# Writing out the search rounds and the expert pipeline of a one-core ViT block as straight code

## The chip, the cores and the metric

The kernel runs on one core of a Trainium2 chip. The metric is the device time of one execution in microseconds (us). Three executions of the kernel before took 1120.83, 1122.74 and 1123.12 us, median 1122.74. The engines are TensorE (PE in the profile; its weight loads are PEld), VectorE (DVE), ScalarE (ACT), GpSimd (POOL) and SyncE (SP), each with a program of its own; they meet by semaphores.

## The reference, cut to what matters

Three stages, 64 images of 169 tokens with 128 channels, 10816 tokens in all, everything in float32:

```
h = tokens(x)                        # shifted patches, norm, 8x8 convolution
h = layernorm(h + attention(h))      # 8 heads, per image
# experts, over all 10816 tokens
probs = softmax(h @ Wr, axis=0)      # over the tokens, for each of 8 experts
vals, idx = top_k(probs.T, 1024)     # 1024 tokens for each expert
y = gelu(h[idx] @ W1 + b1) @ W2 + b2 # 128 -> 512 -> 128
ffn = zeros.at[idx].add(vals * y)    # scatter-add
out = layernorm(h + ffn)
```

## The kernel before, in words

The program has two parts. `tower_tokens` computes tokens and attention image by image. Its pipeline is already straight code on PE, ACT, DVE and POOL; only SP has a loop there. It writes the rows of h (`h_rows`) and the router's logits to memory.

`experts` is what the change touches. It goes through these stages:

1. The logits are read back and exponentiated (`pr`), go through memory once more and come back as 128 partitions of 676 values (`pe_`), 16 partitions for each expert. Each float is split into two 16-bit halves, `key`.
2. The threshold search finds for every expert the value that 1024 tokens reach. It has 15 rounds in base 4: `HI_ROUNDS` = 7 on the high halves and `LO_ROUNDS` = 8 on the low ones (`low`). One round is the function `search` (L1189 to L1200): DVE counts three candidates (`count`, L1186, tile `ge`); PE adds the counts over the 16 partitions of an expert with one matmul (`totals`, L1003, tile `bI`); DVE picks the step (L1194, tile `junk`, result `inc`), forms the next candidates (L1197, `cand`) and moves the base (L1200, `base`). The rounds are a strict chain between DVE and PE. Round 0 is written out on DVE (L1202). Rounds 1 to 6 are a hardware loop (`dve.Fori`, L1203), rounds 7 to 14 another one (L1215). PE has a loop over rounds 0 to 6 (L1005) and one over the low rounds (L1008). Between the two parts DVE writes `halves` and `low` and does one count more (L1207 to L1214).
3. From the thresholds DVE builds tables and a one-hot matrix, PE turns them into row numbers, and DVE writes these as `idx`.
4. The experts. `pipeline` (L843) calls a body for every expert e = -1 to 8, with e = 2q + p. Bodies -1, 0, 1, 6, 7 and 8 are written out. Bodies 2 to 5 are one hardware loop with two turns of two bodies (L849). The same function makes the programs of PE, ACT, DVE and POOL. In a body POOL issues eight gathers (L950, `xg` from `h_rows`, 128 rows each) for the next expert and eight scatter-adds (L970, `yw` into `acc_rows`), in groups of four. PE turns the gathered rows (L1045), runs layer 1 (L1056) and layer 2 (L1066); DVE copies (L1284), adds the bias (L1292, `yb`) and weighs the rows (L1306, `yw`); for a later expert it makes one-hot rows (L1249 and L1251, tiles `oh0` and `oh`) and row numbers (L1278).
5. After the last scatter the rows are loaded, normed and stored.

The order on each engine is that of the code; no scheduler moves anything. Inside a hardware loop the loop variable is in a register, so each wait for a semaphore against a value that grows with the round, and each address that depends on it, is worked out at run time.

Of the kernel before, what the change touches and what calls it, by code (L numbers as in the profile page):

```python
# [29 lines left out]
NEXP, FF, CAP = 8, 512, 1024  # L30
# [661 lines left out]
def experts(nc, ctx, A, h2_dram, lg_dram, e_dram, acc_dram, out):  # L692


    def sb(name, shape, dt=F32):
        return ctx.enter_context(nc.sbuf_tensor(name, shape, dt))

    def sem(name):
        return ctx.enter_context(nc.semaphore(name))
# [4 lines left out]
    HI_ROUNDS, LO_ROUNDS = 7, 8  # L704
    ROUNDS = HI_ROUNDS + LO_ROUNDS
# [29 lines left out]
    key = sb("key", [128, 2, CHUNK], U16)  # L735
# [64 lines left out]
    s_cand = sem("s_cand")  # L800
# [37 lines left out]
    def w(eng, s, v):  # L838
        if isinstance(v, int) and v <= 0:
            return  # L840
        eng.wait_ge(s, v)

    def pipeline(eng, body):  # L843


        body(-1, 1)
        for p in range(2):
            body(0, p)
        with eng.Fori(1, NEXP // 2 - 1) as q:  # L849
            for p in range(2):  # L850
                body(q, p)
        for p in range(2):
            body(NEXP // 2 - 1, p)
        body(NEXP // 2, 0)

    def stages(q, p, u):

# [73 lines left out]
    def _(pool):  # L931
# [23 lines left out]
        def body(q, p):  # L955
            e = 2 * q + p
            for u in range(2):
# [5 lines left out]
                if second:  # L963
# [11 lines left out]
                    if u == 0 and index:  # L975
                        gather(q, p, 1)

        pipeline(pool, body)
        for n in range(NCH):
            pool.wait_ge(s_f6, 3 * n + 3)  # L980
# [9 lines left out]
    def _(pe):  # L990
# [9 lines left out]
        def totals(i, n):  # L1000

            pe.wait_ge(s_cnt, i + 1)
            mm(bI[0][:, 0:n], blk[:], cnt[:, 0:n], start=True, stop=True).then_inc(s_sum, 1)  # L1003

        with pe.Fori(0, HI_ROUNDS) as i:  # L1005
            totals(i, 3)
        totals(HI_ROUNDS, 1)
        with pe.Fori(HI_ROUNDS + 1, ROUNDS + 1) as i:  # L1008
            totals(i, 3)

        pe.wait_ge(s_thr, 1)
        mm(bX[0:R, 0:2 * NEXP], ones[:], halves[:].rearrange("p a e -> p (a e)"), start=True, stop=True).then_inc(s_tld, 1)
# [8 lines left out]
        def body(q, p):  # L1021
# [49 lines left out]
            for u in range(2):  # L1071
# [5 lines left out]
                for k in range(4):  # L1077
# [6 lines left out]
                    if turn and k == 2:  # L1084
                        turned(u)

        pipeline(pe, body)

    @block.scalar
    def _(act):  # L1090
# [5 lines left out]
        def body(q, p):  # L1096
# [20 lines left out]
            for u in range(2):  # L1117
# [5 lines left out]
                for k in range(4):  # L1123
                    if first:
                        gelu(u, k)
                    if index and k < 2:
                        tables(2 + k)

        pipeline(act, body)
        for n in range(NCH):  # L1130
            act.wait_ge(s_fn, n + 1)
# [5 lines left out]
    def _(dve):  # L1137
# [3 lines left out]
        def link(ins):  # L1141

            done[0] += 1
            ins.then_inc(s_d, 1)
            dve.wait_ge(s_d, done[0])
# [37 lines left out]
        def count(keys, n):  # L1183

            for j in range(n):
                ins = V.tensor_scalar(ge[:, j, :], keys, cand[:, j:j + 1], 0.0, ALU.is_ge, ALU.add, accum_out=cnt[:, j:j + 1])  # L1186
            ins.then_inc(s_cnt, 1)

        def search(i, r, keys):  # L1189

            dve.wait_ge(s_cand, r)
            count(keys, 3)
            dve.wait_ge(s_sum, i + 1)
            V.scalar_tensor_tensor(junk[:], bI[0][:, 0:3], need[:, 0:1], steps[:, bass.ds(r * 6, 3)], ALU.is_ge,  # L1194
                                   ALU.mult, accum_out=inc[:]).then_inc(s_inc, 1)
            dve.wait_ge(s_inc, r + 1)
            V.scalar_tensor_tensor(cand[:], steps[:, bass.ds(r * 6 + 9, 3)], inc[:, 0:1],  # L1197
                                   base[:, 0:1].to_broadcast([128, 3]), ALU.add, ALU.add).then_inc(s_cand, 1)
            dve.wait_ge(s_cand, r + 1)
            V.tensor_tensor(base[:], base[:], inc[:], ALU.add).then_inc(s_base, 1)  # L1200

        search(0, 0, key[:, 1, :])  # L1202
        with dve.Fori(1, HI_ROUNDS) as i:  # L1203
            search(i, i, key[:, 1, :])
        dve.wait_ge(s_base, HI_ROUNDS)

# [5 lines left out]
        V.tensor_scalar(need[:], bI[0][:, 0:1], -1.0, CAP - 0.5, ALU.mult, ALU.add)  # L1212
        V.memset(base[:], 0.0)
        link(V.tensor_copy(cand[:], steps[:, HI_ROUNDS * 6 + 3:HI_ROUNDS * 6 + 6]))  # L1214
        with dve.Fori(HI_ROUNDS, ROUNDS) as i:  # L1215
            search(i + 1, i, low[:])
        dve.wait_ge(s_base, ROUNDS)
        V.tensor_scalar(halves[:, 0, :], owner[:], base[:, 0:1], None, ALU.mult).then_inc(s_thr, 1)
# [237 lines left out]
```

## Time and profile before

| what | value |
|---|---|
| times of three runs | 1120.83, 1122.74, 1123.12 us |
| the profiled execution, its time | 1125.08 us |
| the same, its span (first to last instruction) | 1123.0 us |
| tower, until the logits are back | 0 to 754 us of the span |
| search, 15 rounds | 768 to 838 us |
| tables up to the first gather | 838 to 864 us |
| experts | 864 to 1080 us |
| last norm | 1080 to 1123 us |
| instructions in the tower, 0 to 754 us | PE 9037 matmuls and as many loads, DVE 1371 |
| copy of `h_rows` into `acc_rows` | issued at 764.4 us, 5408 KB, landed after 21.3 us |
| mean granted clock of TensorE | 0.881 of full speed |

The profile is of one execution, 2.34 us longer than the median of the three timed ones, of which 2.08 us lie outside its span. Times in the rows are counted from the start of the span. A row of the timeline gives the start, the duration, the engine, the line of the kernel, the operation, and in brackets how long the engine had been idle before it and what ended that. An instruction with an accumulator shows a second short record (`DVE_READ_ACCUMULATOR`), which lies inside the first and ends it. "issue" is idle time for which the profile shows no releaser. Register, branch and wait instructions have no rows: they are seen as gaps only.

### The profile page before, as it was taken

To read this page: it belongs to the slowest core of one execution; us is meant where nothing else is said; L and a number is where in the kernel's file an instruction comes from. 1 tells how busy PE (TensorE), PEld (TensorE's weight loads), DVE (VectorE), ACT (ScalarE), POOL (GpSimd) and SP (SyncE) were. 2 spreads that over 40 slices of the span, in tenths; PEclk is the share of its full clock that TensorE was granted. 3 is DMA by queue.
4 is the path that set the end of the run, shared out by engine and by line. 5 is a ranking of instruction groups with operands and counts; after the bars stand their busy time and mean duration, and the time that the engine had idled before them with its cause. 6 is when DMAs were issued, how large, how long until landed. Compare 5 with 4: busy or idle time off the path is not lost. (4 is left out here: it accounts for less than half of the span.)

```text
span 1123.0 us, 27431 instructions
## 1 busy us (share of the span) xinstructions
PE 882.7 (79%) x9913; PEld 705.4 (63%) x9913; DVE 707.3 (63%) x2106; ACT 436.8 (39%) x1066; POOL 519.8 (46%) x754
## 2 busy tenths in 40 slices
PE   5899999999999999999999999731112887778700
PEld 4677887778787887887887887520112665556500
DVE  4367777777777777777777776526776544333236
ACT  0144545545545545545445455410000433222217
POOL 3434444444444445445445443000001588888757
PEclk8599999999999999999999999955555999898955
DMA  6000010010011011001000000037000144333365
GB/s 227 1 2 12 12 54 20 9 51 26 9 49 28 9 40 38 9 23 54 8 12 12 9 12 11 9 85 254 0 0 7 36 73 65 61 61 59 36 182 232
DMA packets 55664, 53.21 MB, mean 47 GB/s; under 512 B 18815, under 2 KB 50496, under 8 KB 55288
## 3 DMA queue, kind: packets, MB, share of 16 engines
q1 hardware_dynamic: 44280, 43.17, 12.7%
q0 software_dynamic: 11264, 8.40, 5.7%
q8 instruction: 80, 1.31, 0.5%
q14 instruction: 40, 0.33, 0.1%
HBM read 35.58 MB, written 21.50 MB: 51 GB/s over the span
## 5 line engine op out<-in xcount | busy, mean ns | idle before, releaser
L497 ACT ACTIVATE pT<-ring 85x680 f32<-85x680 f32 x256 | 187.5, 732 | 315.7 <-PE ring L358 315.6
L614 DVE TENSOR_REDUCE mp<-ring 85x4 f32<-85x676 f32 x256 | 218.8, 855 | 38.0 <-PE ring L353 32.6
L353 PE MATMUL ring<-ks,qs 32*85 32x170 f32 x2048 | 211.6, 323 | 11.1 <-DVE mp L614 4.1
L358 PE MATMUL ring<-qs,ks 32*85 32x170 f32 x2048 | 211.0, 322 | 1.4 <-ACT pT L497 0.8
L353 PEld LDWEIGHTS ring<-ks,qs 32*85 32x85 f32 x2048 | 135.3, 149 | 69.8 <-DVE mp L614 35.8
L281 POOL TENSOR_TENSOR gx<-xz,tokpack 128x169 f32<-128x169 f32 x320 | 162.8, 534 | 7.1 <-DMA tokpack<-in_tokpack 7.1
L358 PEld LDWEIGHTS ring<-qs,ks 32*85 32x85 f32 x2048 | 134.9, 149 | 3.1 <-ACT pT L497 1.7
L950 POOL DMA_INDIRECT xg<-h_rows,idx x64 | 64.4, 1006 | 141.8 <-issue 133.8
L377 PE MATMUL bank<-gx,tokpack 128*128 128x170 f32 x640 | 119.1, 318 | 0.3 <-issue 0.3
L970 POOL DMA_INDIRECT acc_rows<-yw,sidx x64 | 102.1, 1595 | 23.0 <-issue 17.7
L293 POOL TENSOR_TENSOR rs<-ve,mhalf 85x2 f32<-85x2 f32 x64 | 44.3, 692 | 143.4 <-DVE ve L631 143.4
L286 POOL TENSOR_TENSOR sq<-yT 128x170 f32<-128x170 f32 x64 | 30.0, 469 | 171.0 <-DVE yT L681 171.0
L377 PEld LDWEIGHTS bank<-gx,tokpack 128*128 128x128 f32 x640 | 101.1, 198 | 0.7 <-issue 0.5
L370 PE MATMUL bank<-pT,va 85*32 85x170 f32 (+1 forms) x2048 | 89.7, 316 | 0.0
L1107 ACT ACTIVATE hT<-bH,b1e 128x512 f32<-128x512 f32 x64 | 44.0, 687 | 115.3 <-PE bH L1056 114.7
L1066 PEld LDWEIGHTS bO<-w,hT 128*128 128x128 f32 x512 | 70.4, 201 | 26.4 <-issue 26.3
L622 DVE STREAM_TRANSPOSE oU<-bank 128x384 f32<-128x384 f32 x64 | 37.3, 583 | 73.7 <-PE bank L370 73.7
L298 POOL TENSOR_TENSOR rs<-ve,mhalf 85x2 f32<-85x2 f32 x64 | 46.5, 727 | 79.0 <-DVE ve L656 79.0
L1056 PE MATMUL bH<-xgT,w 128*128 128x512 f32 x128 | 71.7, 644 | 1.0 <-DVE xgT L1284 1.0
L1066 PE MATMUL bO<-w,hT 128*128 128x128 f32 x512 | 70.3, 284 | 0.0
L370 PEld LDWEIGHTS bank<-pT,va 85*32 85x32 f32 (+1 forms) x2048 | 60.9, 111 | 8.3 <-issue 0.2
L1114 ACT ACTIVATE tabs<-bI 128x418 f32<-128x418 f32 x32 | 16.6, 519 | 124.0 <-PE bI L1031 123.9
(194 smaller groups left out, 1666.5 us busy)
## 6 DMA issues: line engine op xcount, KB each, us to landing
xz<-in_xz SPq DMA_DIRECT2D x64, 182.5 KB, 3.8
acc_rows<-h_rows SPq DMA_DIRECT2D x1, 5408.0 KB, 21.3
w<-in_W SPq DMA_DIRECT2D x16, 256.0 KB, 3.5
fin<-acc_rows SPq DMA_DIRECT2D x4, 896.0 KB, 9.7
out_tokens<-fin SPq DMA_DIRECT2D x4, 896.0 KB, 3.5
h_rows<-h SPq DMA_DIRECT2D x64, 42.5 KB
h_rows<-h SPq DMA_DIRECT2D x64, 42.0 KB
tokpack<-in_tokpack SPq DMA_DIRECT2D x1, 1165.0 KB, 7.7
```

The lines of the kernel that those rows point to most:

```text
L281: ins = G.tensor_tensor(out[:, v], src, gm[:, v], ALU.mult)
L298: G.tensor_tensor(rs[:], ve[:], mhalf[0:HT, 0:2], ALU.pow).then_inc(s_rs, 1)
L353: plain = mm(ring[0:HT, u, t * TP:t * TP + TP], qs[rows, (r + 3) % 4, G, half(t)], ks[rows, (r + 3) % 4, G, :], start=True, stop=True)
L358: turned = mm(ring[0:HT, 2 + u, t * TP:t * TP + TP], ks[rows, (r + 2) % 4, G, half(t)], qs[rows, (r + 2) % 4, G, :], start=True, stop=True)
L370: ins = mm(b5[32 * h:32 * h + 32, G * 192:G * 192 + TP], va[0:n, (r + 1) % 4, k, 2 * h + G, :], pT[0:n, (r + 1) % 2, G, h, k, :], start=(k ...
L377: ins = mm(b4[:, 0:TP], wt[:, v, :], gx[:, (r + 6) % 2, v, :], start=(v == 0), stop=(v == VER - 1))
L497: activation(pT[:, r % 2, G, h:h + 2].rearrange("p h t c -> p h (t c)"), ring[0:HT, 2:4, 0:2 * TP], ACT.Exp).then_inc(s_e, 1)
L614: V.tensor_reduce(mp[:, :, G, at:at + 33:32].rearrange("p t h -> p h t"), ring[0:HT, 0:2, 0:2 * TP].rearrange("p h (t c) -> p h t c", t=2) ...
L950: nc.gpsimd.indirect_dma_start(out=xg[:, 1 - p, k, :], out_offset=None, in_=h2_dram, in_offset=bass.IndirectOffsetOnAxis(ap=idx[:, 1 - p, ...
L970: nc.gpsimd.indirect_dma_start(out=acc_dram, in_=yw[:, 1 - u, k, :], in_offset=None, out_offset=bass.IndirectOffsetOnAxis(ap=sidx[:, 1 - u ...
L1056: mm(bH[f % 3][:], w1[:, p, f * 128:(f + 1) * 128], xgT[:, u, :], start=True, stop=True).then_inc(s_h, 1)
L1066: ins = mm(bO[1 - u][:, k * E:(k + 1) * E], hT[:, 1 - u, f, k * 128:(k + 1) * 128], w2[:, par, f, :], start=(f == 0), stop=(f == 3))
```

## The change

All loops of `experts` but those of SyncE are written out by Python's own `for`. In the search all rounds are now calls with a whole number, on DVE and on PE. In the pipeline all ten bodies are such calls, on PE, ACT, DVE and POOL. The helper `w` leaves out the wait of the first round, which is for a value of 0. The same operations run on the same tiles in the same order. `tower_tokens`, SyncE's program and the arithmetic are as before.

```
     def pipeline(eng, body):
-        body(-1, 1)
-        for p in range(2):
-            body(0, p)
-        with eng.Fori(1, NEXP // 2 - 1) as q:
-            for p in range(2):
-                body(q, p)
-        for p in range(2):
-            body(NEXP // 2 - 1, p)
-        body(NEXP // 2, 0)
+        for e in range(-1, NEXP + 1):
+            body(e // 2, e % 2)
...
-        with pe.Fori(0, HI_ROUNDS) as i:
-            totals(i, 3)
-        totals(HI_ROUNDS, 1)
-        with pe.Fori(HI_ROUNDS + 1, ROUNDS + 1) as i:
-            totals(i, 3)
+        for i in range(ROUNDS + 1):
+            totals(i, 1 if i == HI_ROUNDS else 3)
...
-            dve.wait_ge(s_cand, r)
+            w(dve, s_cand, r)
             count(keys, 3)
...
-        search(0, 0, key[:, 1, :])
-        with dve.Fori(1, HI_ROUNDS) as i:
+        for i in range(HI_ROUNDS):
             search(i, i, key[:, 1, :])
...
-        with dve.Fori(HI_ROUNDS, ROUNDS) as i:
+        for i in range(HI_ROUNDS, ROUNDS):
             search(i + 1, i, low[:])
```

On DVE, one round of the search inside the loop over the low halves, before. `ge`, `junk`, `cand` and `base` are the steps named above; the two last rows are the loop's end, and what stands in brackets is the wait that the instruction carries:

```order
L1186 TENSOR_SCALAR ge,cnt<-low,cand 128x676 [waits s_cand]
L1186 TENSOR_SCALAR ge,cnt<-low,cand 128x676 x2
L1193 REGISTER_ALU
L1194 ISA [waits s_count_sum]
L1194 SCALAR_TENSOR_TENSOR junk,inc<-bI,need,steps 128x3
L1196 REGISTER_ALU
L1197 ISA [waits s_inc]
L1197 SCALAR_TENSOR_TENSOR cand<-steps,inc,base 128x3
L1200 TENSOR_TENSOR base<-base,inc 128x1 [waits s_cand]
L1215 REGISTER_ALU
L1215 COMPARE_AND_BRANCH
```

The same round after the change:

```order
L1176 TENSOR_SCALAR ge,cnt<-low,cand 128x676 [waits s_cand]
L1176 TENSOR_SCALAR ge,cnt<-low,cand 128x676 x2
L1184 SCALAR_TENSOR_TENSOR junk,inc<-bI,need,steps 128x3 [waits s_count_sum]
L1187 SCALAR_TENSOR_TENSOR cand<-steps,inc,base 128x3 [waits s_inc]
L1190 TENSOR_TENSOR base<-base,inc 128x1 [waits s_cand]
```

The six instructions for registers, for separate waits and for the branch are gone; the waits now sit on the instructions that need them. The lines are ten lower because the file is shorter.

On POOL, from the last scatters of body 1 to the first ones of body 2, where the loop of the experts began, before:

```order
L970 DMA acc_rows<-yw,sidx 10816x128 [waits s_scattered1,s_y_weighted,s_scattered0]
L970 DMA acc_rows<-yw,sidx 10816x128 x3
L849 UNCONDITIONAL_BRANCH
L849 ISA
L841 REGISTER_ALU [waits s_idx]
L950 DMA xg<-h_rows,idx 128x128 [waits s_xg_turned]
L950 DMA xg<-h_rows,idx 128x128 x3
L970 DMA acc_rows<-yw,sidx 10816x128 [waits s_y_weighted]
```

After:

```order
L963 DMA acc_rows<-yw,sidx 10816x128 [waits s_scattered1,s_y_weighted,s_scattered0]
L963 DMA acc_rows<-yw,sidx 10816x128 x3
L943 DMA xg<-h_rows,idx 128x128 [waits s_idx,s_xg_turned]
L943 DMA xg<-h_rows,idx 128x128 x3
L963 DMA acc_rows<-yw,sidx 10816x128 [waits s_y_weighted]
```

Three instructions between the groups are gone; gathers and scatters stand in the same order.

## Rows read from the trace of the kernel before

**Rows 1.** Windows: length; PE, PEld, DVE, ACT, POOL busy (count); clock; DMA share; GB/s.

```profile
768.00:838.00 70.00, 9.78 (x34) 8.39 (x34) 50.69 (x159) 0.00 (x0) 0.00 (x0) 0.50 0.21 70
864.00:1080.00 216.00, 156.19 (x816) 118.51 (x816) 77.84 (x314) 59.81 (x101) 166.47 (x128) 0.88 0.35 54
```

**Rows 2.** Timeline of round 0, written out: start, duration, engine, line, operation.

```profile
767.85 0.92 DVE L1186 TENSOR_SCALAR_CACHE_REDUCE ge<-key,cand 128x676 uint16<-128x676 uint16 x1
...
770.50 0.58 PE L1003 MATMUL bI<-cnt,blk 128*128 128x3 f32 x2 [10.96 <-DVE ge L1186]
771.12 0.22 DVE L1194 SCALAR_TENSOR_TENSOR junk<-bI,need,steps 128x3 f32<-128x3 f32 x1 [0.68 <-PE bI L1003]
...
771.39 0.22 DVE L1197 SCALAR_TENSOR_TENSOR cand<-steps,inc,base 128x3 f32<-128x3 f32 x1
771.65 0.16 DVE L1200 TENSOR_TENSOR base<-base,inc 128x1 f32<-128x1 f32 x1
771.86 0.92 DVE L1186 TENSOR_SCALAR_CACHE_REDUCE ge<-key,cand 128x676 uint16<-128x676 uint16 x1
```

**Rows 3.** Timeline of rounds 5 and 6, in the first loop, and its end.

```profile
789.48 0.92 DVE L1186 TENSOR_SCALAR_CACHE_REDUCE ge<-key,cand 128x676 uint16<-128x676 uint16 x1 [0.22 <-issue]
...
792.87 0.22 DVE L1194 SCALAR_TENSOR_TENSOR junk<-bI,need,steps 128x3 f32<-128x3 f32 x1 [0.79 <-PE bI L1003]
...
793.24 0.22 DVE L1197 SCALAR_TENSOR_TENSOR cand<-steps,inc,base 128x3 f32<-128x3 f32 x1
...
793.87 0.92 DVE L1186 TENSOR_SCALAR_CACHE_REDUCE ge<-key,cand 128x676 uint16<-128x676 uint16 x1 [0.22 <-issue]
...
797.89 0.16 DVE L1200 TENSOR_TENSOR base<-base,inc 128x1 f32<-128x1 f32 x1
...
798.09 0.23 DVE L1207 TENSOR_SCALAR halves<-owner,base 128x8 f32<-128x8 f32 x1
```

**Rows 4.** Timeline of the second loop, rounds 7 to 14: entry, two points, end.

```profile
800.93 0.16 DVE L1214 COPY cand<-steps 128x3 f32<-128x3 f32 x1
...
801.31 0.92 DVE L1186 TENSOR_SCALAR_CACHE_REDUCE ge<-low,cand 128x676 uint16<-128x676 uint16 x1 [0.22 <-DVE cand L1214]
...
804.70 0.22 DVE L1194 SCALAR_TENSOR_TENSOR junk<-bI,need,steps 128x3 f32<-128x3 f32 x1 [0.79 <-PE bI L1003]
...
805.35 0.22 DVE L1197 SCALAR_TENSOR_TENSOR cand<-steps,inc,base 128x3 f32<-128x3 f32 x1
...
819.64 0.92 DVE L1186 TENSOR_SCALAR_CACHE_REDUCE ge<-low,cand 128x676 uint16<-128x676 uint16 x1 [0.31 <-issue]
...
837.34 0.23 DVE L1218 TENSOR_SCALAR halves<-owner,base 128x8 f32<-128x8 f32 x1
```

**Rows 5.** Timeline of DVE, body -1: an instruction whose wait is long over.

```profile
862.83 0.17 DVE L1278 TENSOR_TENSOR idx<-loc,tabs 128x8 uint32<-128x8 f32 x1
862.92 0.75 DVE L1249 TENSOR_SCALAR oh<-slots,start 104x1024 f32<-104x1024 f32 x1
```

**Rows 6.** Timeline of POOL: first gathers of bodies 2 and 6, first scatter of 7.

```profile
927.48 1.02 POOL L950 DMA_INDIRECT xg<-h_rows,idx  x1 [0.30 <-issue]
...
1029.64 1.02 POOL L950 DMA_INDIRECT xg<-h_rows,idx  x1 [0.30 <-issue]
...
1054.92 1.56 POOL L970 DMA_INDIRECT acc_rows<-yw,sidx  x1 [0.30 <-issue]
```

**Rows 7.** Timeline in body 2: weighted rows, the one-hot, scatters of POOL.

```profile
924.40 0.69 DVE L1306 TENSOR_TENSOR yw<-yb,swgt 128x512 f32<-128x512 f32 x1
925.01 0.75 DVE L1249 TENSOR_SCALAR oh<-slots,start 104x1024 f32<-104x1024 f32 x1
...
925.44 1.74 POOL L970 DMA_INDIRECT acc_rows<-yw,sidx  x1 [0.30 <-DVE yw L1306]
...
932.59 1.62 POOL L970 DMA_INDIRECT acc_rows<-yw,sidx  x1 [0.30 <-issue]
```

**Rows 8.** Waits of PEld in the tower, 60 to 745 us: total, times, longest.

```profile
PEld bank L470 <- issue: 4.8, 16, 1.3
```

## The prediction

> **What bounds the kernel now.** I read four views in this order: the windows by stage, to see which engine a stage waits for; the timeline of DVE and PE in the search; the timeline of POOL against DVE in the experts; and the waits of the tower, to see what straight code costs there.
>
> The windows [rows 1] show two different stages. In the search (768 to 838 us) PE works 9.78 of 70 us and DVE 50.69; POOL and ACT do nothing. No engine is full. It is a chain of fifteen rounds, so every tenth of a microsecond between two of its instructions counts fifteen times. In the experts (864 to 1080 us) POOL is busy 166.47 of 216 us, with 128 DMA instructions, and between two of them lie 0.30 us each time [rows 6, 7]: 128 times 0.30 is 38, together 205 of 216 us. POOL makes descriptors back to back, and the other engines wait for what it fetches.
>
> Round 0 of the search stands outside the loop, rounds 1 to 14 inside one. So the profile has both forms of the same round.
>
> **The search, round by round.** Round 0 [rows 2]: from the first count (767.85) to the matmul (770.50) 2.65 us; to `junk` (771.12) 0.62; to `cand` (771.39) 0.27; to `base` (771.65) 0.26; to the next count (771.86) 0.21. That is 4.01 us. Round 5, in the loop [rows 3], takes 789.48 to 793.87, 4.39 us. From its `junk` to its `cand` are 0.37 instead of 0.27. The listing of the change says why: in the loop the wait stands in an instruction of its own, behind one that works out a register, and the operation comes only after it. In round 0 the wait is part of the operation.
>
> After the change all rounds have the form of round 0, and one thing more. Between `base` and the next count, even at the end of round 0, stood a branch into the loop. It is gone too. What is left is a count whose wait is already over when `base` starts, since `base` waited for the same value. For such a pair there is a row [rows 5]: `idx` starts at 862.83 after a wait of its own, and the next instruction, whose wait was long over, at 862.92, 0.09 us later. So I take 0.09 in place of 0.21. A round is then 2.65 + 0.62 + 0.27 + 0.26 + 0.09 = 3.89 us. The two ends of this cost: 0.21, if the branch was free and the short form of round 0 is all there is to win, and 0.09. I take 0.09, because the rows have it for the same pair of conditions.
>
> The sums, each with a last round that ends at `halves`, which really waits for `base`, 0.20 us after it started [797.89 to 798.09 in rows 3]; that round is 2.65 + 0.62 + 0.27 + 0.26 + 0.20 = 4.00:
>
> - High rounds 0 to 6. Before: 767.85 to 798.09, 30.24 us [rows 2, 3]. After: 6 x 3.89 + 4.00 = 27.34. Gain 2.90.
> - Entry to the low rounds. Before: `cand` at 800.93, first count at 801.31, 0.38 us [rows 4]; a branch stands between. After: as at round 0, where `cand` waits for nothing either and a start follows its 0.16 us by some 0.04, so 0.20. Gain 0.18.
> - Low rounds 7 to 14. Before: 801.31 to 837.34, 36.03 us [rows 4]. After: 7 x 3.89 + 4.00 = 31.23. Gain 4.80.
>
> Together 7.88 us. With 0.21 in place of 0.09 at thirteen places it is 7.88 - 13 x 0.12 = 6.32 us. PE's loops over the same rounds give nothing more: its matmul starts 0.05 to 0.06 us behind the last count in both forms, as its registers are worked out while it waits for DVE. What stands between the two groups of rounds was straight code before. All of the gain lies on the path: DVE has nothing else to do, and up to the first gather each step waits for the one before. The transfer of `h_rows` into `acc_rows`, which POOL needs before its first gather, was issued at 764 us and took 21.3 us (both in the table), so it is no new end.
>
> **The experts.** Bodies 2 to 5 were in the loop. On POOL they took 927.48 to 1029.64, 102.16 us, or 25.54 each; body 6, straight code, took 1029.64 to 1054.92, 25.28 us [rows 6]. The 0.30 us between two DMA instructions is the same in both. So all that a loop can have cost POOL is 4 x 0.26 = 1.04 us. I don't count this as gain, since the rows show what makes up much of it: the last scatter of a body takes 1.74 us when it starts at 925.44 while DVE still runs the one-hot row from 925.01 to 925.76 [rows 7], while the usual one takes 1.56 [rows 6]. Body 6 makes no one-hot row. That cost stays. It depends on how the two engines stand to each other, and this may move by the 0.1 us or so that DVE and PE save on registers: I take -0.2 us for all four bodies, with -1.0 as the one end. The other end: if a gather starts while DVE is in an operation of 0.75 us, it can lose up to that, and at four bodies 4 x 0.75 = 3.0 us at most, less the 0.2 each that they pay now, +2.2.
>
> The instructions for registers that PE, ACT and DVE lose in the experts are hidden: DVE has the weighted rows ready at 925.09 (924.40 + 0.69), and POOL scatters them from 932.59 on [rows 7], so 7.5 us of cover. The gain there is nothing, since POOL has its 16 descriptors' work in each body whatever the others do. Its own register and branch instructions are also hidden behind a DMA instruction that takes 0.94 us or more.
>
> Sum: 7.88 + 0.2 = 8.1 us. The profiled execution took 1125.08 us, so it would take 1117.0; the median of the three is 2.34 us lower, 1122.74, and 8.1 less gives 1114.6.
>
> **What straight code may cost.** The code that DVE runs in the search grows from three short pieces to 15 rounds. The nearest rows on what unread code costs are these. In the tower, which is straight code for 754 us on four engines, the longest wait with no releaser on PEld is 1.3 us, and this line has 16 waits of 4.8 us in all [rows 8]. At the first turn of the second loop `cand` comes 0.65 us after `junk` [rows 4], 0.27 more than in the other turns: that may be new code coming in. I take 0, with one to two stalls of 1.3 us as the bound.
>
> The Trainium skill, Runtime: NRT & Kernel Launch, "Instruction fetch mechanics", says that code comes in blocks of 256 instructions, each fetched ahead while the one before runs, so that passing into the next is mostly hidden, and that a taken branch out of the blocks at hand stalls. The search adds fewer than a hundred instructions to DVE, so by that rule there is at most one more block there, and the tower's rows agree: no wait that repeats with the length of a block stands out in them.
>
> **The rivals.**
>
> A. Only the separate waits go; from `base` to the next count it stays 0.21 us. Gain 6.32, time 1116.4. For it: the only row of exactly this pair [rows 2] has 0.21. Against it: a branch stood in between.
>
> B. Only the branch counts. If the wait in round 0 looked shorter for another reason (the start of the chain), the gain is what stands before the first count of a round: 0.22 us idle in the first loop and 0.31 in the second [rows 3, 4], against 0.05 without a loop [rows 2]. 5 x 0.17 + 7 x 0.26 = 2.7 us, time 1120.0. Against it: the 0.27 between `junk` and `cand` has nothing to do with the start.
>
> The Trainium skill, Advanced Engine Details and Errata, "Control Flow Timing", gives 108 ns for a compare-and-branch; with twelve taken ones an estimate from that page would be 1.3 us and 1121.4. The trace has 0.17 and more at a loop's end, so it goes beyond that figure, since a register is stepped as well.
>
> C. Slower. The mechanism: the written-out rounds stall DVE for instructions once in a round, between `base` and the count, where the loop had them at hand. At the 1.3 us of [rows 8] this is 14 x 1.3 = 18.2 us, less 7.9: +10.3, time 1133. It turns into a loss beyond 7.9 / 14 = 0.56 us a round. Against it: in the tower PE takes 9037 matmuls with their loads in 754 us as straight code, twelve pairs a microsecond, where a round of the search has a dozen instructions in 4 us; its longest such wait is the 1.3 us, once, and 4.8 us over 16 waits is 0.3 each. At 0.3 a round the loss would not be reached.
>
> D. The search wins as forecast, and the experts give some back: gathers fall into DVE's one-hot operations, +2.2 us, time 1117.0 instead of 1114.6.
>
> **How the numbers follow.** Chances: the forecast 0.62, A 0.17, D 0.11, B 0.06, C 0.04. The three before lie within 2.3 us, so a median is good to about 1.2. The forecast's own range is 7.9 + 1.0 + 1.2 below and 6.3 with 1.2 above it, 1112.6 to 1117.6. The range of 8 in 10 takes in A and D, each with a stall of 1.3 us or so on top: up to 1118.6, and from 1112.0. Two runs of this kernel can't be told apart within 0.2%, 2.2 us: below 1120.5 is faster, above 1125.0 slower. A, D and the forecast are faster, B lies at the bound and is split. Faster 0.92, same 0.05, slower 0.03.
>
> **What would show it.** In the profile after: rounds of 3.9 us with `junk` 0.62 behind the matmul, `cand` 0.27 behind `junk`, the next count 0.1 behind `base`; if the last is 0.2, A is right. If `junk` and `cand` keep 0.73 and 0.37, B. If an idle "issue" of half a microsecond or more stands in every round, C. From the first count to the last `halves` it should be 69.5 - 7.9 = 61.6 us. POOL from its first gather to its last scatter should take 215 us as before, 25.3 to 25.5 us a body; D would show as scatters or gathers of 1.7 us and more at the turn of the bodies. The tower should be as it was. The forecast is wrong if the time is over 1118.6 or the search is not shorter by at least 6 us.

## The result, and the profile after

The changed kernel is faster by 0.9%. On one chip its eight runs have a median of 1113.43 us (1107.27 to 1114.73) against 1122.23 us for the kernel before. One run of the kernel before took 1184.35 us, in a second, slower state of the chip; it counts in that median and not in the ratio, which is that of the means of the other runs, 1111.96 and 1122.22 us: 0.9909, with a 95% interval of 0.9886 to 0.9932. The forecast was 1114.6 us, with a range of 1112.0 to 1118.6.

The profiled executions were 1109.62 us (span 1107.6) after and 1125.08 us (span 1123.0) before. They differ by 15.5 us, more than the medians do, so the first question is where each piece of it lies. This table is read from the timelines: the first count of the search, the last `halves`, the first gather and the end of the last scatter on POOL.

| stage | before, us | after, us | difference |
|---|---|---|---|
| up to the first count | 767.85 | 759.99 | -7.86 |
| search, first count to last `halves` | 69.49 | 61.38 | -8.11 |
| tables, to the first gather | 26.75 | 26.69 | -0.06 |
| experts, first gather to end of last scatter | 215.40 | 216.49 | +1.09 |
| the rest of the span | 43.5 | 43.0 | -0.5 |

The search gained what the change promised. The first line is as large, but it lies ahead of everything that was changed; it has a part of its own below.

The windows after, with the columns of [rows 1]. POOL's work in the experts is the same to 0.3 us, and the granted clock of the two stages is the same.

```profile
760.00:822.00 62.00, 9.75 (x34) 8.37 (x34) 49.51 (x159) 0.00 (x0) 0.00 (x0) 0.50 0.22 73
848.00:1064.00 216.00, 157.68 (x816) 119.42 (x816) 77.85 (x314) 59.98 (x101) 166.16 (x128) 0.88 0.34 54
```

The timeline of the first rounds after, with the end of the high rounds and the entry to the low ones. The first six rows answer to [rows 2], the others to [rows 3, 4].

```profile
759.99 0.92 DVE L1176 TENSOR_SCALAR_CACHE_REDUCE ge<-key,cand 128x676 uint16<-128x676 uint16 x1
...
762.65 0.59 PE L996 MATMUL bI<-cnt,blk 128*128 128x3 f32 x2 [11.18 <-DVE ge L1176]
...
763.27 0.22 DVE L1184 SCALAR_TENSOR_TENSOR junk<-bI,need,steps 128x3 f32<-128x3 f32 x1 [0.68 <-PE bI L996]
...
763.54 0.22 DVE L1187 SCALAR_TENSOR_TENSOR cand<-steps,inc,base 128x3 f32<-128x3 f32 x1
763.79 0.16 DVE L1190 TENSOR_TENSOR base<-base,inc 128x1 f32<-128x1 f32 x1
763.87 0.91 DVE L1176 TENSOR_SCALAR_CACHE_REDUCE ge<-key,cand 128x676 uint16<-128x676 uint16 x1
...
787.23 0.23 DVE L1196 TENSOR_SCALAR halves<-owner,base 128x8 f32<-128x8 f32 x1
...
790.07 0.17 DVE L1203 COPY cand<-steps 128x3 f32<-128x3 f32 x1
...
790.27 0.92 DVE L1176 TENSOR_SCALAR_CACHE_REDUCE ge<-low,cand 128x676 uint16<-128x676 uint16 x1
...
821.37 0.23 DVE L1207 TENSOR_SCALAR halves<-owner,base 128x8 f32<-128x8 f32 x1
```

A round goes from 759.99 to 763.87, 3.88 us, and all rounds with another count behind them in their group are 3.87 or 3.88. `junk` comes 0.62 behind the matmul, `cand` 0.27 behind `junk`, `base` 0.25 behind `cand`, and the next count 0.08 behind `base`. The high rounds take 27.24 us, the entry 0.20, the low rounds 31.10.

The groups of instructions of DVE in this stretch show the same by sums. The columns are count, busy time and mean; then the idle time before the group and what ended it. First before, then after:

```profile
L1186 DVE TENSOR_SCALAR_CACHE_REDUCE ge<-low,cand 128x676 uint16<-128x676 uint16 x24 | 20.7, 914 | 2.4 <-issue 2.2 <-DVE cand L1214 0.2
L1186 DVE TENSOR_SCALAR_CACHE_REDUCE ge<-key,cand 128x676 uint16<-128x676 uint16 x22 | 19.1, 915 | 1.2 <-issue 1.1
L1197 DVE SCALAR_TENSOR_TENSOR cand<-steps,inc,base 128x3 f32<-128x3 f32 x15 | 3.3, 222 | 2.0
L1194 DVE SCALAR_TENSOR_TENSOR junk<-bI,need,steps 128x3 f32<-128x3 f32 x15 | 3.3, 221 | 11.7 <-PE bI L1003 11.7
```

```profile
L1176 DVE TENSOR_SCALAR_CACHE_REDUCE ge<-low,cand 128x676 uint16<-128x676 uint16 x24 | 20.7, 912 | 0.0
L1176 DVE TENSOR_SCALAR_CACHE_REDUCE ge<-key,cand 128x676 uint16<-128x676 uint16 x22 | 19.0, 912 | 0.1
L1187 DVE SCALAR_TENSOR_TENSOR cand<-steps,inc,base 128x3 f32<-128x3 f32 x15 | 3.3, 222 | 0.5
L1184 DVE SCALAR_TENSOR_TENSOR junk<-bI,need,steps 128x3 f32<-128x3 f32 x15 | 3.3, 221 | 10.2 <-PE bI L996 10.2
```

The busy times don't change. Idle time before the counts falls by 3.5 us (the branches), before `cand` by 1.5 and before `junk` by 1.5 (the waits of their own). Those are 6.5 of the 8.1 us. The rest is in starts that now overlap the end of the instruction before, which an idle column can't show.

The starts in the two timelines, summed over the fifteen rounds, show all of it by place. From the matmul to `junk` 1.60 us are gone, from `junk` to `cand` 1.86, from `base` to what follows 4.45, and between the two groups of rounds 0.19.

### The profile page after: what moved, and what is told of

It is laid out like the page before. It is cut to its first block and busy times, and to the rows that moved or that the text cites. A ratio compares the mean times of both kernels' runs of the same rounds, so it can differ in the third digit from the quotient of the medians.

```text
span 1107.6 us, 27110 instructions
## 1 busy us (share of the span) xinstructions
PE 875.4 (79%) x9913; PEld 699.6 (63%) x9913; DVE 705.5 (64%) x2106; ACT 437.4 (39%) x1066; POOL 520.4 (47%) x754
## 5 line engine op out<-in xcount | busy, mean ns | idle before, releaser
L353 PE MATMUL ring<-ks,qs 32*85 32x170 f32 x2048 | 209.1, 320 | 11.1 <-DVE mp L614 4.1
```

Of the source, the lines that this page charges most:

```text
L353: plain = mm(ring[0:HT, u, t * TP:t * TP + TP], qs[rows, (r + 3) % 4, G, half(t)], ks[rows, (r + 3) % 4, G, :], start=True, stop=True)
```

## The experiments

**The two halves of the change alone.** e1_search_only is the changed kernel with the experts' loop put back. e2_experts_only is the kernel before with only that loop written out.

```diff
 e1_search_only, against the changed kernel
-        for e in range(-1, NEXP + 1):
-            body(e // 2, e % 2)
+        body(-1, 1)
+        ...
+        with eng.Fori(1, NEXP // 2 - 1) as q:
+            for p in range(2):
+                body(q, p)
+        ...
 e2_experts_only, against the kernel before: the same lines the other way
```

> Only the rounds of the search are written out (VectorE and TensorE); the experts keep their loop. Theory (the gain of the change is the search alone): first count to the last halves 61.4 us, as in the changed kernel, against 69.5 before; the experts from the first gather to the end of the last scatter 215 to 216.5 us; the time as the changed kernel, 0.9% under before. Rival (a part of the 8.8 us is won in the experts): 1 us or more slower than the changed kernel in the experts' stage. Both leave the start of the tower open: full clock is granted there either at about 42 us or at about 59 us of the span, which moves a run by some 7.8 us.

> Only the pipeline of the experts is written out; the search keeps its loops. Theory (the gain is the search alone): search 69.5 us, experts 215 to 216.5 us, time within 0.2% of before unless the clock of the tower's start differs. Rival (loops cost in the experts): 1 us or more faster than before in the experts' stage.

With the search alone the ratio is 0.9931 (0.9889 to 0.9973), and its search takes 61.38 us, as in the full change. With the experts alone it is 0.9996 (0.9966 to 1.0026), and the search takes 69.50. So the gain is the search's. Writing out the experts gives nothing, as the sum had it, and in this one profile it even took 218.18 us instead of 215.40; what that is follows further down.

**PE's loop.** e3_pe_rounds_only writes out the experts and PE's rounds, and leaves DVE's rounds in their loops.

```diff
-        with pe.Fori(0, HI_ROUNDS) as i:
-            totals(i, 3)
-        totals(HI_ROUNDS, 1)
-        with pe.Fori(HI_ROUNDS + 1, ROUNDS + 1) as i:
-            totals(i, 3)
+        for i in range(ROUNDS + 1):
+            totals(i, 1 if i == HI_ROUNDS else 3)
```

> TensorE's rounds of the search are written out, VectorE's stay loops (the experts are written out as in the changed kernel). Theory (TensorE works out its registers while it waits for VectorE): the search stays at 69.5 us and a round at 4.39 and 4.50 us. Rival (part of the gain is TensorE's): a round 0.1 us or more shorter, the search 68 us or less.

This kernel was run once. The search took 69.47 us (69.49 before); the rounds in the loops took 4.39 to 4.42 us in the first and 4.49 to 4.52 in the second, whose first one took 4.82, all as before. PE's loop cost nothing: it is worked off while PE waits for DVE.

**Waits or branches.** Two edits of DVE's rounds, each run once, part the two costs. e4_register_waits keeps most rounds without a branch between them, but leaves their numbers in a register, so that each wait is an instruction of its own. e5_branches_only has fixed numbers in each round, but puts a loop of one turn around it.

```diff
 e4_register_waits, against the changed kernel
-        for i in range(HI_ROUNDS):
-            search(i, i, key[:, 1, :])
+        search(0, 0, key[:, 1, :])
+        with dve.Fori(0, 2) as q:
+            for k in range(3):
+                search(q * 3 + (k + 1), q * 3 + (k + 1), key[:, 1, :])
 (the low rounds likewise, two turns of four rounds)
 e5_branches_only, against the changed kernel
         for i in range(HI_ROUNDS):
-            search(i, i, key[:, 1, :])
+            with dve.Fori(1, 2) as q:
+                search(i, i, key[:, 1, :])
 (the low rounds likewise)
```

> As the changed kernel, but VectorE's rounds 1 to 6 are two turns of a loop of three rounds and rounds 7 to 14 two turns of four, so every round waits against a register and only two rounds of each group end in a branch. Theory (register waits cost 0.11 before junk and 0.10 before cand, the branch 0.3 to 0.4 before the count): in rounds without a branch junk starts 0.73 behind the matmul, cand 0.37 behind junk, the next count 0.08 behind base, a round of 4.09 us. Rival (all is the branch): such rounds take 3.88 us.

> As the changed kernel, but each round of VectorE stands in a loop of one turn: a branch in, a register step and a compare-and-branch at its end, while waits and addresses are constants. Theory: junk 0.62 behind the matmul, cand 0.27 behind junk as in the changed kernel; the next count 0.35 to 0.5 behind base instead of 0.08, so a round of 4.15 to 4.3 us. Rival (a branch is hidden and only the register waits cost): 3.88 us a round.

The timeline of DVE in e4_register_waits, in a round with no branch behind it, and in the round that ends with the turn of the first loop:

```profile
777.02 0.22 DVE L1184 SCALAR_TENSOR_TENSOR junk<-bI,need,steps 128x3 f32<-128x3 f32 x1 [0.79 <-PE bI L996]
...
777.39 0.22 DVE L1187 SCALAR_TENSOR_TENSOR cand<-steps,inc,base 128x3 f32<-128x3 f32 x1
777.65 0.16 DVE L1190 TENSOR_TENSOR base<-base,inc 128x1 f32<-128x1 f32 x1
777.73 0.91 DVE L1176 TENSOR_SCALAR_CACHE_REDUCE ge<-key,cand 128x676 uint16<-128x676 uint16 x1
...
781.11 0.22 DVE L1184 SCALAR_TENSOR_TENSOR junk<-bI,need,steps 128x3 f32<-128x3 f32 x1 [0.79 <-PE bI L996]
...
781.74 0.22 DVE L1187 SCALAR_TENSOR_TENSOR cand<-steps,inc,base 128x3 f32<-128x3 f32 x1
782.00 0.16 DVE L1190 TENSOR_TENSOR base<-base,inc 128x1 f32<-128x1 f32 x1
782.54 0.92 DVE L1176 TENSOR_SCALAR_CACHE_REDUCE ge<-key,cand 128x676 uint16<-128x676 uint16 x1 [0.38 <-issue]
```

And in e5_branches_only:

```profile
767.27 0.22 DVE L1184 SCALAR_TENSOR_TENSOR junk<-bI,need,steps 128x3 f32<-128x3 f32 x1 [0.68 <-PE bI L996]
...
767.54 0.22 DVE L1187 SCALAR_TENSOR_TENSOR cand<-steps,inc,base 128x3 f32<-128x3 f32 x1
767.80 0.16 DVE L1190 TENSOR_TENSOR base<-base,inc 128x1 f32<-128x1 f32 x1
768.06 0.92 DVE L1176 TENSOR_SCALAR_CACHE_REDUCE ge<-key,cand 128x676 uint16<-128x676 uint16 x1
```

The two costs stand in different places. With the waits apart, a round is 4.09 us: 0.11 more before `junk` (0.79 idle instead of 0.68) and 0.10 more before `cand` (0.37 instead of 0.27). The next count stays 0.08 behind `base`, although it too waits against a register: what it waits for was reached before `base` started. With a loop of one turn around each round, a round is 4.06 to 4.07, and the whole 0.19 stands between `base` and the count (0.26 instead of 0.08). That is less than the 0.35 to 0.5 that was expected.

The searches took 65.87 and 64.06 us, so the first edit costs 4.49 us and the second 2.68. The 4.49 are not waits alone. Before `junk` and `cand` stand 3.3 of them; 1.2 stand at the ways into the loops and at the two turns back, from `base` to the count 0.54 and 0.43 instead of 0.08. The 3.3 hold one stall of 0.26, between `junk` and `cand` of the round in the rows at 781.11. The first round of the loop before over the low halves has the same one (0.65 in [rows 4]), and the straight rounds have none. What it is, no run tells.

The loop before paid both costs, and more than their sum: 0.51 a round in the high rounds, of which 0.21 and 0.19 are these. The other 0.1 (0.2 in the low rounds), some 2 us in all, lies like the branch between `base` and the next count. Two things differ there from the loop of one turn: the branch goes back, and the count waits against a register right behind it. No run has one without the other, so this quarter of the gain is shown to belong to the loop, and which of the two it pays for stays open.

The Trainium skill (Advanced Engine Details and Errata, "Control Flow Timing") gives 108 ns for a compare-and-branch. The loop of one turn, which also steps a register and is branched into, costs 0.19 us here, and the turns that go back 0.30 to 0.46 (with a count behind them that waits against a register). So the page's figure alone is too low for what a loop costs here.

**What holds POOL up.** The prediction took the long scatters of 1.74 us for an overlap with DVE's one-hot row. To test it, e6_more_one_hot adds four more operations like the first half of a one-hot row to each of bodies 1 to 5; e6_more_reduce adds three reductions over the same operand. Each was run once.

```diff
                 if u == 1 and index:
                     onehot(e + 2)
+                    if e >= 1:
+                        for k in range(4):
+                            V.tensor_scalar(spare[:, k * CAP:(k + 1) * CAP], slots[:], start[:, 0:1], None, ALU.is_ge)
 in e6_more_reduce three times, in place of it:
+                            V.tensor_reduce(spare1[:, k:k + 1], slots[:], AX.X, ALU.max)
```

> The changed kernel with four more one-hot comparisons (VectorE tensor_scalar, 104x1024 float32, 0.75 us each, into a scratch tile) behind the one-hot of bodies 1 to 5, 3.0 us a body. VectorE is some 7 us ahead of GpSimd there. Theory (this operation holds GpSimd's descriptor writing up while it runs): GpSimd's DMA instructions at the turn of these bodies grow, and a body takes 1.5 to 3 us more than 25.3. Rival (GpSimd's long instructions are its own or the memory's): a body stays at 25.3 to 25.5 us.

> The control of the run above: in the same place three tensor_reduce over the same 104x1024 tile (one input, no fast mode, some 1.2 us each), about 3.6 us of VectorE a body. Theory (only operations that use a second read of the memory beside the first hold GpSimd up): a body stays at 25.3 to 25.5 us. Rival (any work of VectorE does): it grows by 1.5 us or more, as with the comparisons.

Bodies 2 to 6 of e6_more_one_hot took 26.32, 25.57, 25.51, 25.50 and 25.52 us, against 26.16, 25.48, 25.36, 25.44 and 25.30: 0.1 to 0.2 more each, where 1.5 to 3 were expected. The experts took 217.57 us, against 216.49. With the reductions they took 215.19, so those cost nothing. The theory as it was sized has fallen: POOL does not stop while DVE works. The rows show what it does. First e6_more_one_hot:

```profile
939.57 1.28 DVE L1242 SCALAR_TENSOR_TENSOR oh<-slots,end,oh 104x1024 f32<-104x1024 f32 x1
940.77 2.79 DVE L1308 TENSOR_SCALAR spare<-slots,start 104x1024 f32<-104x1024 f32 x4
...
939.34 1.62 POOL L965 DMA_INDIRECT acc_rows<-yw,sidx  x1 [0.30 <-issue]
```

Then e2_experts_only, the profile with the longest experts:

```profile
921.93 1.28 DVE L1244 SCALAR_TENSOR_TENSOR oh<-slots,end,oh 104x1024 f32<-104x1024 f32 x1
...
919.98 1.99 POOL L963 DMA_INDIRECT acc_rows<-yw,sidx  x1 [0.30 <-issue]
922.28 2.36 POOL L963 DMA_INDIRECT acc_rows<-yw,sidx  x1 [0.30 <-issue]
```

And e6_more_reduce, where a gather starts 0.49 us into three reductions:

```profile
911.99 3.46 DVE L1308 TENSOR_REDUCE spare<-slots 104x1 f32<-104x1024 f32 x3
...
912.48 1.02 POOL L945 DMA_INDIRECT xg<-h_rows,idx  x1 [0.30 <-issue]
```

The scatter at 939.34 ran 1.62 us, 0.06 above the usual 1.56, although an operation of 1.28 us began on DVE 0.23 after it. The one at 922.28 began 0.35 behind such an operation, with 0.93 of it to go, and took 2.36 us, 0.8 more. (The one at 919.98 met an addition of `yb`.) The gather at 912.48 met a reduction and took its usual 1.02.

What a DMA instruction of POOL takes beside the usual one at its place in the group of four was counted over the profiles of before, after and e6_more_one_hot. If it starts while one of the two one-hot operations runs, it is longer by about what is left of that operation, mostly 0.1 to 0.2 us less: 13 starts in the first operation, 0.04 to 0.26 us each, and 11 in the second, 0.02 to 0.97. The starts with DVE idle, over 250, were longer by 0.0. The four extra operations follow the same rule: 10 starts fell into them, all with 0.18 to 0.26 us left, and were longer by 0.04 to 0.13, 0.8 us together, about what the bodies grew by. In e6_more_reduce 14 starts fell into reductions with 0.35 to 1.13 us left, and none was longer by more than 0.01. The multiplications into `yw` hold POOL too, by up to 0.47 us with 0.60 left. So one DMA instruction loses about what is left of one operation at most, and what starts on DVE behind it adds next to nothing. The additions of `yb`, which read PSUM too, held 2 of 21 starts (by 0.3) and the others not; that stays open.

**The clock at the start.** The tower is the same code, yet it ended 7.9 us sooner. e7_warm_start adds small matmuls with no use, 4 to 6 ahead of each of three waits in the tower's first bodies; e11_changed_again is the changed kernel, once more, on another chip.

```diff
+                warm(i, 5)            # 5 matmuls of 128 columns, only in the first bodies
                 pe.wait_ge(s_sy, c + 1)
```

> The changed kernel with extra matmuls (128x128x128 float32 into columns of PSUM that nobody reads) in TensorE's waits of the bodies -7 to -4 of the tower: 5, 4 and 6 of them in front of three waits. Nothing else uses them. Theory (the two groups of times of the changed kernel come from when the full clock is granted at the start, at 42 or 59 us): with the waits filled the grant comes at 42 us or sooner in every run, and all times are in the lower group, 1107 to 1110 us or less. Rival (the moment of the grant has nothing to do with TensorE's waits): two groups as before.

> The changed kernel once more, beside before on one chip. Theory: the difference to before is 8.1 us of the search, and each kernel's times fall into two groups some 6 to 8 us apart, by the moment of the full clock at the tower's start: before near 1114.5 and 1122.5, the changed kernel near 1108 and 1114. So the ratio is between 0.990 and 0.995, by how many runs of each are in which group. Rival (the change itself brings the early clock): the lower group is filled by the changed kernel alone.

Windows of the kernel before, then of the changed one, then one each of e7_warm_start and e11_changed_again. The columns are those of [rows 1]; the granted clock is the third number from the end.

```profile
36.00:42.00 6.00, 3.53 (x19) 3.02 (x18) 1.26 (x5) 3.40 (x7) 3.57 (x7) 0.77 0.01 3
42.00:48.00 6.00, 5.04 (x24) 4.12 (x25) 1.59 (x3) 0.00 (x0) 2.69 (x6) 0.50 0.00 0
48.00:54.00 6.00, 6.00 (x28) 4.74 (x27) 2.38 (x7) 1.39 (x4) 0.23 (x2) 0.50 0.00 0
54.00:60.00 6.00, 6.00 (x29) 5.12 (x28) 2.47 (x8) 0.45 (x1) 2.06 (x3) 0.52 0.00 0
```

```profile
36.00:42.00 6.00, 3.53 (x18) 3.01 (x17) 1.01 (x5) 3.14 (x7) 3.47 (x7) 0.73 0.01 3
42.00:48.00 6.00, 5.04 (x42) 3.94 (x40) 2.75 (x5) 1.19 (x4) 2.94 (x6) 0.99 0.00 0
```

```profile
30.00:36.00 6.00, 4.27 (x35) 4.24 (x35) 1.71 (x5) 2.11 (x4) 3.93 (x9) 1.00 0.01 3
```

```profile
36.00:42.00 6.00, 4.08 (x29) 3.25 (x28) 1.91 (x8) 2.03 (x6) 2.61 (x6) 0.98 0.01 3
```

PE does the same until 42 us (both kernels have 0.50 to 0.56 in the two windows before). Then it has the full clock (2.4 GHz) for good in one execution, and half of it (1.2 GHz) for 18 us more in the other. From there the tower is the same, 7.8 us apart: the attention matmuls behind the first four groups of eight begin at 60.56 us before and at 52.80 after, as these two rows of the timelines show.

```profile
60.56 0.37 PE L353 MATMUL ring<-ks,qs 32*85 32x170 f32 x1
```

```profile
52.80 0.37 PE L353 MATMUL ring<-ks,qs 32*85 32x170 f32 x1
```

It is not the change. With loops in DVE's search, e3_pe_rounds_only got the clock at 42 us (first count at 759.75); with the search written out, e1_search_only got it for good only between 54 and 60 (764.18). The other profiles come out in the same way:

| full clock for good | profiles | first count, us |
|---|---|---|
| from 36 to 48 us | after, e3, e5, e6_more_reduce, e9, e11, e6_more_one_hot | 757.86 to 762.48 |
| from 54 to 60 us | before, e1, e2, e4, e8 | 764.10 to 767.85 |
| by 30 us, extra matmuls at the start | e7, e10 | 758.46, 760.78 |

The table holds a second finding. The extra matmuls brought the clock by 30 us, yet the first count came no sooner than in e11_changed_again, which has none of them and had the clock from 36 us on (757.86). So they are worth no more than an early grant that comes by itself. In e10_warm_both, which has three more of them in each of the same waits of the next body, some 2 us against e7 were lost between 42 and 54 us, at full clock.

So each kernel has two groups of times. Of the 51 runs of the kernel before that stand beside all these kernels (without the one of 1184.35 us), 18 are below 1118, mean 1114.9, and 31 above 1119, mean 1122.3; two lie between. The 16 of the changed kernel: 8 below 1110, mean 1108.2, and 8 above 1112, mean 1113.9. The mean granted clock, on record for 44 of the 51, goes with the group: 0.885 to 0.890 in the lower one, 0.877 to 0.884 in the upper one. In the changed kernel it is 0.890 to 0.893 and 0.883 to 0.889. That is the size of 18 us at half clock, 9 of some 1115 us, or 0.008. Between like groups the change gains 6.7 and 8.4 us, about the 7.5 us that the two profiles differ by from the first count on. e11_changed_again had a ratio of 0.992 (0.989 to 0.995), its own median being 1108.64 us: the size of the change repeats, and its absolute time depends on which group a run falls in. e7_warm_start had a ratio of 0.9916 (0.9884 to 0.9948), and its ten runs spread from 1106.2 to 1112.9 us. All in the lower group, as expected, they were not.

The Trainium skill (TensorE: Matmul & The Clock Gate, Part 1) says that how long a kernel's start stays at half clock varies from run to run, and costs under 1% of a typical span. The traces agree: two executions differ by 7.9 us of 1110, or 0.7%. It is also as much as the whole change brings.

**A faster clock in the search.** All rounds run at half clock (0.50 in the windows). e8_warm_search puts eight matmuls with no use behind each one of the search, and more behind those of the tables; e9_warm_search_fitted has six in the first three rounds, three in the last and eight at the turn to the low rounds too, where e8 has two; e10_warm_both adds to e9 those of e7 and three in one more body.

```diff
             mm(bI[0][:, 0:n], blk[:], cnt[:, 0:n], start=True, stop=True).then_inc(s_sum, 1)
+            for _ in range(8):
+                mm(bH[2][:, 0:128], blk[:], ident[:], start=True, stop=True)
```

> The changed kernel with extra matmuls (128x128x128 float32 into an idle PSUM bank) on TensorE while VectorE counts: 8 after each round's matmul, 11 to 14 after those of the tables. Theory (in the search TensorE's clock is 0.5, and matmul plus its hand-over is part of the chain): the clock goes to 1.0 in the search, junk starts 0.35 to 0.45 behind the matmul instead of 0.62, 2.5 to 4 us less over 15 rounds, and the index matmuls before the first gather take 3 us instead of 5.9; together 5 to 7 us faster than the changed kernel at the same start. Rival (the extra matmuls stand in the way, or the clock stays at 0.5): same or slower, by up to 0.5 us a round.

> The run with extra matmuls in the search, with their number fitted to the gaps: 6 in the first three rounds, 8 in the others, also in front of the single count, and 3 after the last. Theory (in the first version the clock fell once, behind the end of the high rounds where only two stood, and the last eight delayed the matmul behind them): every round from the third on at 3.66 us, no round above 3.9, the search 56 to 58 us, and 1 to 2 us less than that version at the same start; 4 to 6 us faster than the changed kernel. Rival: the clock falls elsewhere, and the gain stays at 2.4 us of the search.

> Both sets of extra matmuls: those of the tower's start (bodies -7 to -3) and those of the search. Theory: the gains add, all runs between 1100 and 1107 us, 0.7 to 1.2% below the changed kernel. Rival: the start is granted late in some runs as well, so two groups remain, and the median is that of the search version alone.

The timeline of a round in e8_warm_search:

```profile
775.88 0.39 PE L1001 MATMUL bI<-cnt,blk 128*128 128x3 f32 x2 [1.39 <-DVE ge L1185]
...
776.30 0.22 DVE L1193 SCALAR_TENSOR_TENSOR junk<-bI,need,steps 128x3 f32<-128x3 f32 x1 [0.48 <-PE bI L1001]
...
793.82 0.58 PE L1001 MATMUL bI<-cnt,blk 128*128 128x1 f32 x2 [2.33 <-DVE ge L1185]
```

At full clock the matmul takes 0.39 us instead of 0.59, and the round 3.66 to 3.67 instead of 3.87. Where only two stood, at the turn to the low rounds, the grant was lost (0.58 again at 793.82), and a round there took 4.15. In e9_warm_search_fitted it held at the turn, but came only after the first four rounds, which took 3.87 to 3.88 (six matmuls stood in three of them). So it won nothing over e8, where 1 to 2 us were expected. The search took 58.98 us (e8), 58.92 (e9) and 58.97 (e10), 2.4 less. The ratios are 0.9878 (0.9803 to 0.9954, only four runs), 0.9895 (0.9861 to 0.9928) and 0.9913 (0.9881 to 0.9946). e9_warm_search_fitted had a median of 1107.18 us on the chip where the changed kernel had 1108.64. The stage is shorter in all three traces, by 2.4 us where 2.5 to 5.4 were expected; that the whole kernel is faster than the changed one, these runs can't tell.

## Why the prediction was right

- **A round.** Forecast 3.89 us = 2.65 + 0.62 + 0.27 + 0.26 + 0.09; measured 3.87 to 3.88 = 2.66 + 0.62 + 0.27 + 0.25 + 0.08. The step that carried the most doubt, the count 0.09 behind `base` after the pair in [rows 5], held. With the 0.21 of round 0 (rival A) the search would have been 1.6 us longer. The 0.21 of round 0 came with the branch into a loop: in e5_branches_only, where branches stand there again, it is 0.26 to 0.31.
- **The sums.** High rounds 27.34, measured 27.24. Entry 0.20, measured 0.20. Low rounds 31.23, measured 31.10. Gain 7.88, measured 8.11.
- **Only the branch (rival B).** It was no rival, but a part, and the larger one. What stands between `base` and the next count fell by 4.5 us and the way into the low rounds by 0.2, against 3.5 us before `junk` and `cand`. B's 2.7 us counted only the idle time there and left out that the starts now overlap. That e5_branches_only measured 2.68 is a coincidence: it is the price of other loops, of one turn each.
- **Stalls for unread code (rival C).** None. No row of the rounds after has "issue" in its idle time. The queue that carries instructions went from 80 to 82 packets of 16 KB in the whole kernel. The Trainium skill (Runtime: NRT & Kernel Launch, "Instruction fetch mechanics") says that passing into the next block of code is mostly hidden, and the trace agrees. The 0.65 in [rows 4], which the prediction held to be new code perhaps, is gone with the loop.
- **PE's loops.** Nothing, as forecast; e3_pe_rounds_only shows it.
- **The experts.** Forecast -0.2 (-1.0 to +2.2), measured +1.1 in the profiled run. The text took one collision per body as a settled cost and the rest as luck; that is right in kind. What failed is a smaller point: most of the +1.1 is not POOL's own work. It waited longer for the first gather of body 0, at 881.90 before and at 866.71 after:

```profile
881.90 1.27 POOL L950 DMA_INDIRECT xg<-h_rows,idx  x1 [7.07 <-DVE idx L1278]
```

```profile
866.71 1.27 POOL L943 DMA_INDIRECT xg<-h_rows,idx  x1 [7.89 <-DVE idx L1267]
...
860.91 1.08 PE L1021 MATMUL bI<-tab,oh 104*128 104x209 f32 x4
```

  The four matmuls into `bI` take 0.87 at full clock and 1.08 here, and they started 4.49 us behind the group ahead of them, against 3.85 before. The windows of that moment, before and then after, show that the clock came back later:

```profile
875.00:877.00 2.00, 2.00 (x8) 1.45 (x8) 1.65 (x14) 1.22 (x3) 0.00 (x0) 0.88 0.11 33
```

```profile
859.00:861.00 2.00, 2.00 (x5) 0.96 (x4) 1.69 (x13) 0.61 (x2) 0.00 (x0) 0.50 0.12 33
```

  It isn't the change either. Over all fourteen profiles the stretch from the first gather to that of body 0 takes 17.45 to 18.66 us, and is longer where the full clock comes back later behind the first gather: 17.45 where it comes 10.6 us behind (e7_warm_start, written out), 17.82 at 11.4 (before), 18.65 at 13.3 (after) and 18.66 at 13.7 (e1_search_only, in a loop).

  Then comes 0.45 us over bodies 1 to 6. Body 2 alone is 0.6 longer, since its first gather met a one-hot operation (0.8 lost); the scatter ahead of it met an addition of `yb` (0.3):

```profile
910.20 1.87 POOL L963 DMA_INDIRECT acc_rows<-yw,sidx  x1 [0.30 <-issue]
912.37 1.83 POOL L943 DMA_INDIRECT xg<-h_rows,idx  x1 [0.30 <-issue]
```

  The gather is rival D's mechanism, at a fifth of its price over the bodies. In e2_experts_only the experts took 2.8 us more than before, beyond D's bound of +2.2. But 0.8 of it is again the wait for the first gather of body 0, and 2.0 the collisions. The bound of 0.75 us for one instruction was too low by itself: it left out the operation of 1.28 us behind the one of 0.75, which took up to 0.97. But it is not a cost of the straight form. In seven profiles with the experts written out and no operations added to the search or the experts, they take 214.7 to 218.2 us, mean 215.8; with the loop 215.39 and 215.40.
- **The tower as it was.** Wrong for the profiled pair, by the 7.9 us of the clock's grant, and no step of the sum allowed for it. The prediction took 2.3 us as the spread of the runs. With both groups the spread of one kernel is 13 us, and a median moves by several with the number of runs in each. So the means of the two kernels differ by 10.3 us, more than the search gave: of the runs before none was in the lower group, of those after three were. That the forecast came within 1.2 us of the median has some luck in it: the three runs of before all lay in the upper group, and five of the eight after did.

## What to carry to other kernels

Where a stage is a chain of short instructions between two engines, count what each step costs in front of its instruction: here a wait against a register cost 0.1 us each time it was not yet over, a loop's turn 0.2 to 0.5, and a wait already over nothing. Writing out such a loop paid (8.1 of 69.5 us), and doing so where an engine was full of its own work (POOL), or waited anyway (PE), paid nothing. Before you compare two profiled executions, compare the granted clock of their first windows, and take the gain from the first instruction that was changed.

## What was not expected of the hardware

- The full clock came for good at 36 to 48 us in some executions of the same tower and between 54 and 60 in others; the first count behind the tower stood at 757.9 to 762.5 us and at 764.1 to 767.9. Matmuls with no use, put into the start, brought it by 30 us, and the tower was no shorter for it than in the best profile without them.
- A POOL DMA instruction is lengthened only by the DVE operation that already runs when it starts, by about what is left of it: up to 0.97 us for the operation of 1.28 us. Reductions, copies out of PSUM and whatever starts on DVE later don't hold it, and the additions that read PSUM mostly don't.
- A loop's turn is not one price: 0.19 us for a loop of one turn, and in e4_register_waits 0.35 and 0.46 for the turns back over four and three rounds. Why these differ, no run tells.
